# First loads on two queues, xT's copies ahead of the first weight split, and eight more warm products

**Trace summary.** How to read it: one execution, slowest core, us unless ns; L and a number is a source line. 1 busy time by engine, 2 the same in 40 slices (tenths; PEclk the granted TensorE clock), 3 DMA queues, 4 the chain that set the end, 5 groups by cost and what they waited for, 6 DMA issues and landing times.

```text
span 207.6 us, 4256 instructions; the slowest of 8 cores (205.6 to 207.6 us)
## 1 busy us (share of the span) xinstructions
PE 188.1 (91%) x1612; PEld 142.1 (68%) x1612; DVE 140.1 (67%) x374; ACT 102.5 (49%) x238; POOL 64.1 (31%) x95
## 2 busy tenths in 40 slices
PE   7399699999999998888799999999999999997882
PEld 2187588888886454677559898888876747456640
DVE  2489979666758387998567755546566559788352
ACT  2284938766535038899516342333344104499210
POOL 0489999999950105000010000000001013800010
PEclk9958999999999999999999999999999999999587
DMA  4999987799000000000000000000000000000000
GB/s 94 296 279 366 312 231 168 179 293 315 14 0 3 0 0 2 3 0 3 0 2 3 3 0 0 3 0 2 3 0 0 3 0 0 0 3 0 3 0 27
DMA packets 4772, 13.55 MB, mean 65 GB/s; under 512 B 656, under 2 KB 1296, under 8 KB 4624
## 3 DMA queue, kind: packets, MB, share of 16 engines
q1 hardware_dynamic: 4752, 13.28, 21.7%
HBM read 13.14 MB, written 0.13 MB: 64 GB/s over the span
## 4 chain that ended last, share of the span: by engine, by line
PE 62%; issue 11%; DVE 10%; ACT 7%; POOL 5%; DMA 3%; SPq 1%; POOLq 0%; DVEq 0%; ACTq 0%
PE pp L461 29%; PE pp L496 14%; PE pp L256 7%; POOL w_lo L1234 3%; DMA scratch<-in_wall 3%; ACT scratch L654 2%; ACT scratch L663 2%; PE pp L892 2%; DVE nmax L614 1%; PE pp L265 1%; DVE scratch L620 1%; DVE glo L323 1%; PE pp L775 1%; PE pp L456 1%; PE pp L1201 1%
## 5 line engine op out<-in xcount | busy, mean ns | idle before, releaser
L461 PE MATMUL pp<-xT_hi,w_hi 128*128 128x256 bf16 x200 | 54.9, 278 | 3.7 <-POOL w_lo L1234 2.0
L461 PE MATMUL pp<-xT_hi,w_lo 128*128 128x256 bf16 x200 | 55.1, 278 | 0.7 <-POOL w_lo L1234 0.7
L461 PE MATMUL pp<-xT_lo,w_hi 128*128 128x256 bf16 x200 | 54.9, 280 | 0.0
L1234 POOL TENSOR_TENSOR w_lo<-scratch,w_hi 128x256 bf16<-128x256 f32 x72 | 50.2, 735 | 3.9 <-ACT w_hi L1248 3.9
L249 POOL TENSOR_TENSOR lnt<-lnt,cf 128x2 f32<-128x2 f32 (+1 forms) x6 | 4.1, 680 | 116.7 <-DVE lnt L236 112.0
L419 ACT ACTIVATE silu<-pp 128x256 f32<-128x256 f32 x50 | 19.0, 382 | 35.9 <-PE pp L461 35.7
L311 DVE TENSOR_TENSOR QKT<-silu,pp 128x256 f32<-128x256 f32 x44 | 18.4, 419 | 23.2 <-ACT silu L419 22.7
L496 PE MATMUL pp<-w_hi,ghi 128*128 128x256 bf16 x100 | 27.2, 272 | 0.9 <-DVE glo L323 0.9
L496 PE MATMUL pp<-w_hi,glo 128*128 128x256 bf16 x100 | 27.2, 272 | 0.0
L496 PE MATMUL pp<-w_lo,ghi 128*128 128x256 bf16 x100 | 27.2, 272 | 0.0
L323 DVE TENSOR_TENSOR glo<-g,ghi 128x256 bf16<-128x256 f32 x50 | 26.3, 527 | 0.4
(11 more groups left out here) (170 smaller groups left out, 288.2 us busy)
## 6 DMA issues: line engine op xcount, KB each, us to landing
scratch<-in_wall SPq DMA_DIRECT2D x25, 384.0 KB, 7.0
wm<-in_wmisc SPq DMA_DIRECT2D x1, 2312.0 KB, 13.6
cf<-in_const_f SPq DMA_DIRECT2D x1, 353.0 KB, 6.3
x<-in_x SPq DMA_DIRECT2D x2, 128.0 KB, 2.5
cb<-in_const_bf SPq DMA_DIRECT2D x1, 224.0 KB, 7.2
out<-x_own SPq DMA_DIRECT2D x1, 128.0 KB, 1.7
cf<-in_const_f SPq DMA_DIRECT2D x1, 74.0 KB, 3.5
gate<-in_gate SPq DMA_DIRECT2D x1, 16.0 KB, 5.2
```

The source lines that it names most:

```text
L461: return nc.tensor.matmul((h1(c), h3(c))[m], w[:, at], xs[:, k * SEQ:(k + 1) * SEQ], start=first, stop=last, skip_group_check=(c == 0))
L1234: nc.gpsimd.tensor_tensor(w_lo[:, at], tile(w_stage[c % STAGES], m), w_hi[:, at], ALU.subtract).then_inc(w_lo_done, 1)
```

**Old kernel.**

- median of 3 runs (lowest to highest): 209.09 us (208.52 to 209.33)
- profiled execution: 209.41 us, span of its slowest core 207.6 us
- spans of the 8 cores: 205.6 to 207.6 us
- PE busy: 188.1 us (91%)
- DVE busy: 140.1 us (67%)
- ACT busy: 102.5 us (49%)
- POOL busy: 64.1 us (31%)

**Reference program.**

```python
x = x + 0.5 * moe(layernorm(x))     # stage 0: 4 of 16 experts by sigmoid gate, and a shared one
x = x + attention(layernorm(x))     # rope, causal
x = x + 0.5 * moe(layernorm(x))     # same weights again
x = x + 0.5 * lora(layernorm(x))
x = x + attention(layernorm(x))     # landmark mask
x = x + 0.5 * lora(layernorm(x))

# moe: w, idx = gate(xt @ gate_w.T);  combine = one-hot sum of w
h1 = einsum('td,eid->tei', xt, W1); h3 = einsum('td,eid->tei', xt, W3)
y  = einsum('tei,edi->td', silu(h1) * h3 * combine, W2) + shared
```

**Modification.** The identity and the gate weights are issued from ScalarE's queue and no longer from SyncE's. The exponents -0.5 and 0.5 are set in SBUF by GpSimd and no longer loaded. ScalarE makes both `xT_hi` before chunk 0's high part, and VectorE both `xTf` before chunk 1's. TensorE runs 16 products on zeros at the start where it ran 11, and three more behind the first stage's transposes.

```diff
-WARM_START = 11
+WARM_START = 16
+WARM_WEIGHTS = 3
...
         def ln_pool(pool, S, n=NT):
-            nc.gpsimd.tensor_tensor(rstd[:, 0:n], var_eps[:, 0:n], c_("minus_half")[:, 0:n], ALU.pow).then_inc(ln_root, 1)
+            nc.gpsimd.tensor_tensor(rstd[:, 0:n], var_eps[:, 0:n], powers[:, 0:n], ALU.pow).then_inc(ln_root, 1)
...
         def moe_vector(dve, S, ready, order=range(NT), split_high=lambda: None, split_low=lambda: None):
             ln_vector(dve, S, x, ready, order=order)
-            split_high()
             for n, k in enumerate((1, 0)):
...
                 nc.vector.tensor_copy(tile(xTf, k, SEQ), moe_psT[k][:, 0:SEQ]).then_inc(S["xtf"], 1)
+            split_high()
...
         def moe_scalar(act, S, split):
             nc.scalar.preload_act_table(ACT.Sigmoid)
-            split(range(0, 1))
             for k in range(KT):
...
                 nc.scalar.activation(tile(xT_hi, k, SEQ), moe_psT[k][:, 0:SEQ], ACT.Copy).then_inc(S["xhi"], 1)
+            split(range(0, 1))
             split(range(1, EARLY))
...
+            if S.place == 0:
+                keep_warm(WARM_WEIGHTS, src=zeros)
             first_up()
...
         @block.sync
-            sp.dma_start(cf[:, 0:FIRST], cf_in[:, 0:FIRST]).then_inc(ld_ident, 16)
             for c in range(CH):
                 sp.dma_start(w_stage[c % STAGES], wall_in[c]).then_inc(ld_w[c % STAGES], 16)
-                if c == 0:
-                    sp.dma_start(gate[:, :], gate_in).then_inc(ld_gate, 16)
...
         @block.gpsimd
-            pool.wait_ge(ld_ident, 16)
+            nc.gpsimd.memset(powers[:, 0:NT], -0.5).then_inc(powers_set, 1)
+            nc.gpsimd.memset(powers[:, NT:2 * NT], 0.5).then_inc(powers_set, 1)
+            pool.wait_ge(powers_set, 2)
             ln_pool(pool, moe[0])
...
         @block.scalar
+            nc.scalar.dma_start(cf[:, 0:FIRST], cf_in[:, 0:FIRST]).then_inc(ld_ident, 16)
+            nc.scalar.dma_start(gate[:, :], gate_in).then_inc(ld_gate, 16)
             moe_scalar(act, moe[0], split)
```

More of the change, by code:

```diff
@@ L74 @@
 CF = {}
-CF_N = _cols(CF, [("ident", P), ("minus_half", NT), ("half", NT), ("lt4", NGRP * NGRP), ("ones", P), ("lt8", LE * LE), ("not_before", 2 * P),
+CF_N = _cols(CF, [("ident", P), ("lt4", NGRP * NGRP), ("ones", P), ("lt8", LE * LE), ("not_before", 2 * P),
                   ("nonlocal", P), ("cos", 2 * 2 * HD), ("sin", 2 * 2 * HD), ("own", NT)])
@@ L147, in build @@
         cb = sb("cb", CB_N, BF16)
-        stats, mv, lnt = sb("stats", NT * 6), sb("mv", NT * 2), sb("lnt", 2 * NT)
+        stats, mv, lnt = sb("stats", NT * 6), sb("mv", NT * 2), sb("lnt", 4 * NT)
         score = sb("score", NT * E)
@@ L197, in build @@
         ld_x, ld_ident = [sem(f"ld_x{q}") for q in range(NT)], sem("ld_ident")
+        powers_set = sem("powers_set")
         warm_up, vector_split = sem("warm_up"), sem("vector_split")
@@ L222, in build @@
         var_eps, rstd = (lnt[:, k * NT:(k + 1) * NT] for k in range(2))
+        powers = lnt[:, 2 * NT:4 * NT]
         def variances(n):
@@ L1104, in mark_pool @@
             pool.wait_ge(S["sq"], NT)
-            nc.gpsimd.tensor_tensor(norm_, sqn, c_("half"), ALU.pow).then_inc(S["roots"], 1)
+            nc.gpsimd.tensor_tensor(norm_, sqn, powers[:, NT:2 * NT], ALU.pow).then_inc(S["roots"], 1)
             pool.wait_ge(S["sqm"], 1)
-            nc.gpsimd.tensor_tensor(mnorm, sqm, c_("half")[:, 0:1], ALU.pow).then_inc(S["roots"], 1)
+            nc.gpsimd.tensor_tensor(mnorm, sqm, powers[:, NT:NT + 1], ALU.pow).then_inc(S["roots"], 1)
             pool.wait_ge(S["xtf"], KT)
@@ L1306, in constants @@
     put(f, CF, "ones", np.ones(P))
-    put(f, CF, "minus_half", [-0.5] * NT)
-    put(f, CF, "half", [0.5] * NT)
     for name, n in (("lt4", NGRP), ("lt8", LE)):
```

**Predicted.** The first 26 us were taken as bound by the chain ending in GpSimd's six low pieces, then TensorE. About 0.4 us from earlier transfers plus 0.4 us from GpSimd's pause gave 0.8 us: 208.3 us, range 207.0 to 209.5 us.

**Effect.** The edit cost 0.81% of the run time.

| | before | after |
|---|---|---|
| median of 9 runs (lowest to highest) | 209.09 us (208.52 to 209.88) | 210.71 us (209.87 to 211.60) |
| profiled execution, us | 209.41 | 209.87 |
| spans of the 8 cores, us | 205.6 to 207.6 | 205.6 to 208.0 |

The ratio after to before is 1.0081, with a 95% interval of 1.0057 to 1.0105: the change made the kernel slower by 0.8%. I had forecast 208.3 us, and at most 209.5 us.

The account below looks back on a forecast made before the run.

Parts of the forecast that it names:

- Chunk 0's high part behind both xT_hi copies: On ScalarE, chunk 0's high part (0.84 us) follows both xT_hi copies, ending at about 8.5 us instead of 8.4 us.
- Transfers brought 0.4 us sooner by an earlier issue: Removing one 0.42 us issue ahead of chunk 0 brings the transfers behind it at most 0.4 us; 0.4 us was counted.
- 0.4 us taken from GpSimd's pause of 0.5 us at 21.7 us: GpSimd's 0.5 us wait for ScalarE's high split at 21.7 us shrinks by about 0.4 us.
- Five products that eat the layernorm's gain: Added TensorE products, 0.21 us each, end at about 6.2 us instead of 5.1, eating most of GpSimd's 0.6 us earlier power.
- My strongest rival: On late-clock cores, five 0.43 us products delay transposes up to 2 us, then chunk 0's split and GpSimd: 210.2 us.
- Logits hardly sooner, and at most 0.7 us more if the clock holds: TensorE's logits start hardly sooner; a held clock halves their 1.52 us, but GpSimd's low pieces limit the extra to 0.7 us.
- TensorE as the limit behind 26 us, and the change leaving it alone: After GpSimd's six low pieces end at 26.24 us, TensorE is the limit and the change does not touch it.

**Why the prediction was wrong.**

The main cause of the slowdown is that the first weight chunk's high part on ScalarE, and GpSimd's low pieces behind it, were put off. The mean start of GpSimd's first low piece went from 8.02 to 9.41 us. Two parts of the change did this: ScalarE's new order, and the two small loads moved to a second queue. With both undone, and nothing else, the ratio to the kernel before went from 1.0081 to 0.9989 (0.9961 to 1.0018). How much each of the two holds is not settled, as the intervals with one of them undone overlap that of the changed kernel.

- **Chunk 0's high part behind both xT_hi copies.** This step failed. I had the end of that high part at 8.5 us where it was 8.4 us, a cost of 0.1 us. It started at 8.50 us on average where it had started at 7.09 us, the moment the chunk landed. The 8.5 us went with warm products that end at 6.2 us on the one core that I read; over all cores the transposes started at 6.98 us, and the second copy also waits for VectorE's copy. With this order alone put back the ratio was 1.003 (0.9994 to 1.0066), and GpSimd started at 8.49 us. With this order alone put into the kernel before, GpSimd started at 10.96 us and the ratio was 1.0109 (1.0058 to 1.016).
- **Transfers brought 0.4 us sooner by an earlier issue.** The sign was wrong. Chunk 0 was issued 0.47 us sooner and landed 0.42 us later, at 7.49 us; the first half of x landed at 3.39 us in place of 2.94 us. Both were back at 7.08 and 2.86 us with the two small loads returned to SyncE's queue, and the ratio was 1.0031 (1.0001 to 1.0061). I had removed an issue slot of 0.42 us from the sum, but added no cost for loads that now move beside x and no longer behind it. The Trainium skill (DMA: Bandwidth & Descriptors, "Queues, rings and completion order") says that each DMA engine takes turns between the queues it has work for; the later landing of x agrees with this. What made chunk 0 late was not taken apart further.
- **0.4 us taken from GpSimd's pause of 0.5 us at 21.7 us.** Nothing was gained there. The high part that ends this pause stands on ScalarE behind the second gated product's copy, and so behind the routing. I had left the routing nearly in its place, and so had no reason for an earlier end of the pause. The chain of core 6 before shows these two, right ahead of the high part at 21.41 us:

```profile
20.54 0.43 DVE g L309
20.99 0.42 ACT ghi L428
```

After the change four cores had this pause, at 21.9 to 22.5 us and 0.51 us long. What counted was another pause of the same length, at 17.2 to 18.3 us on the other seven cores before: it fell into the routing, where two of VectorE's steps took 0.18 us in it and take 0.71 us against GpSimd's work. After the change four cores missed it, where one had, and on them the stretch between two gated products took 4.57 to 4.58 us in place of 3.13 us. On average that is 0.54 us of the 0.96 us by which the first combined g was late. It is not needed for the loss, nor its absence for the cure: with order and queue undone three cores still had the long stretch, and the loss was gone, as the first gated product came 0.84 us sooner. Core 6, from which I worked, was the one core of the kernel before that missed the pause.
- **Five products that eat the layernorm's gain.** The direction was right and the size too small. I had the warm products end at 6.2 us and the layernorm gain 0.6 us. On that core, core 6, they lasted to 7.2 us: each took 0.43 us up to 5.9 us and 0.21 us from there, where the faster pace had come at 4.1 us in the profile of before. The transposes started 0.6 us later than before, at 7.04 us. The gain was small too: GpSimd's power came 0.14 us sooner there, since x landed later. Still, with the eight products taken out the ratio was 1.0049 (1.0017 to 1.0081), and with them kept but order and queue undone it was 0.9989, so they are not the main cause. My strongest rival, transposes up to 2 us late that delay chunk 0's split on cores with products at 0.43 us, for 210.2 us, named the right path, and its time was nearer than mine. The slow pace lasted to 5.9 us or longer on six of the eight cores, but the transposes came only 0.3 us later on average. The split was late mainly because it stands behind the copies: on core 5, where the products sped up at 4.5 us, it still started 1.0 us after its chunk had landed.
- **Logits hardly sooner, and at most 0.7 us more if the clock holds.** The clock did hold: 1.00 up to 20 us on five cores, and logits of 0.96 us in place of 1.73 us there. I expected GpSimd's pieces to be the limit then. The limit met first was ScalarE's program: the score stands behind chunk 3's high part, and that behind the chunk's landing at 12.19 us. With both delaying parts undone the logits ended at 11.0 us on average in place of 12.9 us, and the score still came at 12.64 us. With the score moved ahead of that high part it came at 11.41 us, but the time did not fall (a ratio of 0.9987): the stretch between the two gated products, now against a GpSimd that did not pause in it, took 4.41 us in place of 3.78 us.
- **TensorE as the limit behind 26 us, and the change leaving it alone.** This held: the first combined g, where TensorE's unbroken stretch follows, moved by 0.96 us in the profiles and the mean span of a core by 0.93 us in the timed runs. The median of the kernel's time moved by 1.62 us, more than the mean span of a core, as it is set by the slowest of eight; the extra was not traced.

**What to carry to other kernels.**

An engine with a program order can be idle before its next instruction and still be the wrong place for a swap: ask which work is ready first, and leave that first. Here a 0.84 us split started the moment its chunk landed and held the next copies up by about 0.5 us; behind the copies it started 1.0 us after the landing and put off a 50 us stream of low pieces. Read a chain on several cores before taking a term from it, since one core can be the exception, and before counting an engine's pause as waste, look at what its neighbour does in that time.

**What I had not expected of the hardware.**

The same 128x32 VectorE step took 0.18 us with GpSimd idle and 0.70 to 0.71 us with GpSimd at work, so 0.5 us of pause at the right moment was worth 1.45 us of routing. A score moved 1.23 us sooner therefore gave only 0.17 us at the second gated product. And 88 KB on a second queue, issued beside x, moved the landing of x by 0.45 us and of a 384 KB chunk behind it by 0.42 us, with an issue that was 0.47 us earlier.
